# Scores and transposes in four shared banks, scores of two pairs in a row, and one written list of steps

## The chip, the cores and the metric

The kernel runs on all 8 cores of one Trainium2 chip. Each core works on one of the 8 batch items, and no core talks to another. The metric is the device time of one launch in microseconds, that of the slowest core, as the median of several runs.

## The reference

Four cross-attention layers follow each other. x is (8, 112, 256), the context (8, 375, 512); all is float32. Layers 0, 1 and 3 have 16 heads of 64 columns and are alike:

```
q = x @ Wq; k = ctx @ Wk; v = ctx @ Wv             # 256 or 512 -> 1024
logits = q k^T / 8 + col_bias                      # two token columns per mask, -20 * (1 - mask)
x = x + (softmax(logits) @ v) @ Wo + bo
```

Layer 2 normalises x by its root mean square, has 16 query heads of 16 columns over 4 key and value heads, and ends as x + out @ wo. Keys and values of every layer depend on the context alone, not on x.

## The kernel before, in words

**Work.** A core holds x for 112 rows and the transposed context. A *pair* is two heads of one layer: 8 pairs a layer, n = 0 to 31 over the layers. A *unit* is 256 columns of Wk and Wv of a big layer, so four units a layer and 12 in all. A unit gives two keys pieces (one for each of two pairs) and three values pieces (chunks of 125 context rows).

**Precision.** Float32 operands are split into a rounded high part and a low part, and a product is three fast matmul passes (`PASSES`: high x high, high x low, low x high), for keys and values in `three` (L392). ScalarE writes the high part (`copy`, L604). VectorE (`low`, L748) or GpSimd (L919) subtracts it for the low part. Only the first keys (L400), the first values (L414), queries (L450), outputs (L579) and transposes (L526) take float32 operands whole.

**A pair on its way.** `scores(n)` (L511, in layer 2 L504): for each pass, two matmuls, one for each head, each on 64 of the 128 rows (32 in layer 2), into the two banks `ps_s`. `maximum` (L791, VectorE) adds the bias, finds the row maximum and writes the scores to SBUF. `exp` (L647, ScalarE). `normalise` (L797, L801, VectorE): the reciprocal of the row sum, and the scaling where `NORM` names VectorE; `scale_probs` does it on ScalarE or GpSimd (L941) otherwise. `transpose(n)` (L526) writes 3 x 2 transposes into the two banks `ps_t`; ScalarE rounds each head's to `pT` and VectorE subtracts. `attend(n)` (L554, L543 in layer 2, L392 where the scheme is "plain") multiplies with the values into `ps_pv`; ScalarE, VectorE or GpSimd bring the result to `oT`. `output` (L579) multiplies with Wo and adds into `ps_o`. `result` (L833) adds x, and `turn` (L462) transposes the new x for the next layer.

**PSUM.** Eight banks: two for scores, two for transposes, two for pieces in turn (`ps_p`, with `RINGED`), one for attends, one for outputs. Some queries and turns use a scores bank (`SCORES_BANK`). `scores(n)` waits for the maxima of pair n-1, `transpose(n)` for the subtractions of pair n-1.

**Order.** Each engine runs through the same list `ORDER` and does its part of each step, so its place in the list is its place in that engine's queue. `order()` makes the list: for each n scores(n), transpose of one pair before, attend, output, with lags (`LAGS`), and after each step as many keys and values pieces as the digits in `FILL` say. Exponentials and scalings of a pair come one step behind its scores. The roundings of the weights of unit u are put by `split_after`. The scores of two pairs never follow each other on TensorE. SP issues the loads in a fixed order (L357 to L376). At the start TensorE runs five warm-up matmuls (L428), the first queries, one more warm-up, the matmuls of the token bias (L435), the first keys (L400), and so on.

Of the kernel before, what the change touches and what calls it, by code (L numbers as in the profile page):

```python
# [44 lines left out]
TCH = 3  # L45
# [13 lines left out]
WARM_UP, WARM_UP_AGAIN = 5, 1  # L59
# [17 lines left out]
def writes_by(layer):  # L77
# [5 lines left out]
FILL = (  # L83
# [4 lines left out]
)  # L88

QUERY_SLOTS = ((-1, -1, 0), (-1, 0, 1), (0,), (-1, 0, 3))  # L90

OUT_LATE = (1, 1, 1, 1)

NORM = (("act","dve"),("act","pool"),("dve","pool"),("dve","dve"))

ATTEND = ("dve",) * (2 * PAIRS) + ("plain",) * PAIRS + ("pool",) * (PAIRS - 2) + ("plain",) * 2

LAGS = ((1, 0), (1, 1), (1, 1), (1, 1))


def normed(engine, n, e):

    return sum(NORM[i // PAIRS][j] == engine for i in range(n + 1) for j in range(2) if (i, j) <= (n, e))

# [16 lines left out]
def order():  # L121

    fill = [piece for u in range(UNITS) for piece in
            [("keys", u, p) for p in range(2)] + [("values", u, t) for t in range(TCH)]]
    steps = []

    def step(layer, kind, *which):

        steps.append((kind, *which))
        first = {"output": writes_by(layer - 1), "scores": PAIRS * layer, "queries": 0, "queries2": 0}  # L130
        first["transpose"] = first["attend"] = first["scores"]
        count = int(FILL[layer][kind][which[-1] - first[kind] if kind in first else 0])
        steps.extend(fill[:count])
        del fill[:count]

    def output(layer, n):
        if write_of(n) != write_of(n + 1):
            step(layer, "output", write_of(n))

    for layer, (to_transpose, to_attend) in enumerate(LAGS):  # L140
        first, last = PAIRS * layer, PAIRS * (layer + 1) - 1
        lag = to_transpose + to_attend
        if layer:
            step(layer - 1, "turn", layer)
        kind = ("queries2",) if layer == 2 else ("queries", BIG[layer])
        step(layer, *kind, 0)
        for q, slot in enumerate(QUERY_SLOTS[layer], 1):
            if slot < 0:
                step(layer, *kind, q)
        for n in range(first, last + lag + 2):  # L150
            if n <= last:
                step(layer, "scores", n)
            if first <= n - to_transpose <= last:
                step(layer, "transpose", n - to_transpose)
            for q, slot in enumerate(QUERY_SLOTS[layer], 1):
                if n - first == slot:
                    step(layer, *kind, q)
            early = n > last and not OUT_LATE[layer] and n - lag <= last
            if early and n - lag - 1 >= first:
                output(layer, n - lag - 1)  # L160
            if first <= n - lag <= last:
                step(layer, "attend", n - lag)
            if not early and n - lag - 1 >= first:
                output(layer, n - lag - 1)
        if layer == 1:
            step(1, "keys2")
    assert not fill, fill
    return steps
# [5 lines left out]
assert NUMBER[("keys", 0, 1)] == NUMBER[("keys", 0, 0)] + 1  # L174

SCORES_BANK = {("keys", 0, 1): 0, ("queries", 0, 0): 1, ("queries", 1, 0): 1, ("queries2", 0): 1, ("queries", 2, 0): 1,
# [4 lines left out]
AT = {step: i for i, step in enumerate(ORDER)}  # L181
for u in range(UNITS):
# [9 lines left out]
def split_after(kind, u, last):  # L192

    lead = 7
    steps = ORDER[AT[(kind, u - 2, last)] + 1:AT[(kind, u, 0)] - lead]
    return [step for step in steps if step[0] == "attend"][:1] or steps[-1:]


SPLIT_AFTER = {(kind, u): split_after(kind, u, last)[0] for u in range(2, UNITS) for kind, last in (("keys", 1), ("values", TCH - 1))}


def program(nc, io, out):
    with ExitStack() as ctx:
# [64 lines left out]
        ps_s, ps_t, ps_p, ps_pv, ps_o = bank[0:2], bank[2:4], bank[4:6], bank[6], bank[7]  # L268
        BIAS_BANKS = (*ps_t, ps_pv)
# [12 lines left out]
        def piece_bank(m):  # L282
            if m in RINGED:
                return ps_p[RINGED.index(m) % 2]
            return ps_s[SCORES_BANK[PIECES[m]]]
# [44 lines left out]
        def _(sp):  # L330
# [26 lines left out]
            sp.dma_start(x_wq[:, 0, :, 0:S + first_quarter], io["xT_wq"]).then_inc(sems["dma_x_wq"], 16)  # L357
# [702 lines left out]
```

## Time and profile before

| | us |
|---|---|
| median of 3 runs | 222.63 |
| runs, lowest and highest | 222.17, 223.92 |
| span of the profiled execution, slowest core | 220.8 |
| spans of the 8 cores | 220.0 to 220.8 |
| TensorE busy | 209.9 |
| VectorE busy | 147.5 |
| ScalarE busy | 137.1 |
| GpSimd busy | 91.9 |

The span goes from the first to the last instruction of the core in one profiled execution; the page gives no other time for that execution. The median of the runs is 1.8 us above that span. Busy times are unions of the intervals in which an engine executes something; matmuls are pipelined, so a busy TensorE is not one at its peak, and the starts of two neighbouring matmuls say more than their durations.

### The profile page before, as it was taken

How to read it: one execution, taken by the hardware profiler on the slowest of the kernel's cores; microseconds unless marked ns; L12 is line 12 of the kernel's file. 1: busy time of each engine (PE TensorE's matmuls, PEld its weight loads, DVE VectorE, ACT ScalarE, POOL GpSimd, SP SyncE). 2: the span in 40 equal slices, each digit the busy share in tenths (PEclk: the TensorE clock that was granted, in tenths of full speed). 3: DMA queues.
4: the chain of work that ended last, by engine and by line, in shares of the span. 5: the costliest groups of instructions: out<-in, count | busy, mean ns of one | idle time of the engine just before them, and what ended most of it. 6: DMA issues, size and time to landing. Idle time of an engine off the chain costs nothing.

```text
span 220.8 us, 4262 instructions; the slowest of 8 cores (220.0 to 220.8 us)
## 1 busy us (share of the span) xinstructions
PE 209.9 (95%) x1475; PEld 186.5 (84%) x1475; DVE 147.5 (67%) x454; ACT 137.1 (62%) x345; POOL 91.9 (42%) x136
## 2 busy tenths in 40 slices
PE   4699999999999999999999998899999999999994
PEld 3558999898989999999889897779988888988782
DVE  0444379878569635566866876488898737988871
ACT  2165499665588423876948566467976624777870
POOL 2031748850428440258927563213857110035430
PEclk9999999999999999999999999999999999999999
DMA  5999642769931794012530322000000000000000
GB/s 74 285 311 333 211 145 95 229 202 285 349 116 45 206 246 171 4 37 70 174 104 0 98 95 95 0 4 0 0 3 0 1 3 0 1 3 0 0 3 21
DMA packets 8260, 22.20 MB, mean 101 GB/s; under 512 B 848, under 2 KB 3776, under 8 KB 7856
## 3 DMA queue, kind: packets, MB, share of 16 engines
q1 hardware_dynamic: 8016, 21.89, 32.4%
q8 instruction: 12, 0.20, 0.4%
q10 hardware_dynamic: 224, 0.04, 0.2%
q14 instruction: 8, 0.07, 0.1%
HBM read 21.82 MB, written 0.11 MB: 99 GB/s over the span
## 4 chain that ended last, share of the span: by engine, by line
PE 90%; DMA 3%; DVE 3%; ACT 2%; issue 1%; ACTq 0%
PE bank L392 45%; PE bank L526 11%; PE bank L511 8%; PE bank L554 6%; PE bank L579 5%; PE bank L450 5%; DMA x_wq<-in_xT_wq 3%; PE bank L400 3%; PE bank L543 3%; PE bank L504 2%; PE bank L414 1%; ACT probs L647 1%; ACT v L604 1%; PE bank L475 0%; DVE probs L791 0%
## 5 line engine op out<-in xcount | busy, mean ns | idle before, releaser
L919 POOL TENSOR_TENSOR wv_lo<-wv_raw,wv_hi 128x256 fp32r<-128x256 f32 (+1 forms) x46 | 33.8, 766 | 27.6 <-ACT wv_hi L604 27.6
L919 POOL TENSOR_TENSOR wk_lo<-wk_raw,wk_hi 128x256 fp32r<-128x256 f32 (+1 forms) x45 | 32.9, 763 | 24.2 <-ACT wk_hi L604 24.2
L392 PE MATMUL bank<-wv_hi,ctxT_hi 128*125 128x256 f32 (+1 forms) x140 | 41.9, 300 | 0.1
L392 PE MATMUL bank<-wv_lo,ctxT_hi 128*125 128x256 f32 (+1 forms) x140 | 39.7, 283 | 0.0
L392 PE MATMUL bank<-wv_hi,ctxT_lo 128*125 128x256 f32 (+1 forms) x140 | 39.7, 283 | 0.0
L647 ACT ACTIVATE probs<-probs,neg_max 112x375 f32<-112x375 f32 x64 | 38.3, 607 | 0.0
L604 ACT ACTIVATE pT<-bank 125x336 fp32r<-125x336 f32 x64 | 25.6, 449 | 15.8 <-PE bank L526 15.6
L392 PE MATMUL bank<-ctxT_hi,wk_hi 128*128 128x376 f32 x92 | 32.5, 353 | 0.0
L392 PE MATMUL bank<-ctxT_lo,wk_hi 128*128 128x376 f32 x92 | 30.8, 335 | 0.0
L392 PE MATMUL bank<-ctxT_hi,wk_lo 128*128 128x376 f32 x92 | 30.6, 333 | 0.0
L748 DVE TENSOR_TENSOR pT<-bank,pT 125x336 fp32r<-125x336 f32 x64 | 29.5, 502 | 1.3 <-ACT pT L604 1.0
L526 PEld LDWEIGHTS bank<-ident,probs 112*125 112x125 f32 x192 | 24.0, 188 | 6.5 <-issue 5.1
L941 POOL TENSOR_TENSOR probs<-probs,row_inv 112x375 f32<-112x375 f32 x16 | 13.0, 811 | 39.2 <-DVE row_inv L797 39.2
L748 DVE TENSOR_TENSOR v<-bank,v 125x256 fp32r<-125x256 f32 (+1 forms) x39 | 15.7, 408 | 20.2 <-ACT v L604 19.9
L526 PE MATMUL bank<-ident,probs 112*125 112x112 f32 x192 | 28.8, 284 | 0.1
L392 PEld LDWEIGHTS bank<-wv_hi,ctxT_hi 128*125 128x125 f32 x140 | 26.1, 186 | 0.9 <-issue 0.5
L604 ACT ACTIVATE v<-bank 125x256 fp32r<-125x256 f32 (+1 forms) x39 | 14.0, 368 | 19.9 <-PE bank L392 18.3
L392 PEld LDWEIGHTS bank<-wv_lo,ctxT_hi 128*125 128x125 f32 x140 | 26.1, 186 | 0.1
L392 PEld LDWEIGHTS bank<-wv_hi,ctxT_lo 128*125 128x125 f32 x140 | 26.0, 186 | 0.0
L748 DVE TENSOR_TENSOR kT_lo<-bank,kT_hi 128x376 fp32r<-128x376 f32 x24 | 13.2, 550 | 18.3 <-ACT kT_hi L604 18.2
L791 DVE CUSTOM_DVE_ANT_0 probs<-bank,neg_bias 112x375 f32<-112x375 f32 x48 | 24.3, 544 | 1.0 <-PE bank L511 0.8
L604 ACT ACTIVATE kT_hi<-bank 128x376 fp32r<-128x376 f32 x24 | 11.6, 483 | 20.1 <-PE bank L392 18.8
(99 smaller groups left out, 388.6 us busy)
## 6 DMA issues: line engine op xcount, KB each, us to landing
wv_raw<-in_wv SPq DMA_DIRECT2D x11, 512.0 KB, 4.5
wk_raw<-in_wk SPq DMA_DIRECT2D x11, 512.0 KB, 4.2
wo<-in_wo SPq DMA_DIRECT2D x3, 1024.0 KB, 12.6
x_wq<-in_wq SPq DMA_DIRECT2D x2, 1024.0 KB, 8.7
first<-in_ctxT_wk SPq DMA_DIRECT2D x4, 316.0 KB, 8.0
x_wq<-in_wq SPq DMA_DIRECT2D x1, 768.0 KB, 11.8
wv_raw<-in_wv_wide SPq DMA_DIRECT2D x1, 640.0 KB, 5.9
rows_in<-in_rows SPq DMA_DIRECT2D x1, 560.0 KB, 6.2
```

The source lines that it names most:

```text
L392: last = nc.tensor.matmul(dst, lhs(a, c), rhs(b, c), start=(i == 0), stop=(i == total - 1))
L450: last = nc.tensor.matmul(dst[:, p * S:(p + 1) * S], wq[:, i % 2, c, first:first + P], x[:, c, :], start=(c == 0), stop=(c == CC - 1))
L511: last = nc.tensor.matmul(ps_s[e][0:S, 0:TP], qT[a][half(e), u % QUARTERS, p, :], kT[b][half(e), u % RING, p, :], start=(a == b), stop=(a ...
L526: last = nc.tensor.transpose(ps_t[e][0:TK, t * S:(t + 1) * S], probs[:, n % HELD, e, t * TK:(t + 1) * TK], ident[0:S, 0:S])
L554: last = nc.tensor.matmul(ps_pv[:, products(e)], v[:, u % RING, t, (2 * p + e) * P:(2 * p + e + 1) * P], pT[:, n % 2, t, e].rearrange("p p ...
L579: nc.tensor.matmul(ps_o[0:S, 0:C], oT[:, w % 2, :], weights, start=first, stop=(i == PAIRS - 1)).then_inc(sems["pe_wo"], 1)
L604: return nc.scalar.activation(dst, src, ACT.Copy, scale=scale)
L647: nc.scalar.activation(probs[:, n % HELD, e, :], probs[:, n % HELD, e, :], ACT.Exp, bias=neg_max[:, n % HELD, e:e + 1], scale=-1.0, accum_ ...
L748: return nc.vector.tensor_tensor(dst, src, hi.bitcast(F32), ALU.subtract)
L791: nc.vector.tensor_tensor_reduce(out=probs[:, n % HELD, e, :], in0=ps_s[e][0:S, 0:T], in1=bias, scale=1.0, scalar=3.0e38, op0=ALU.add, op1 ...
L919: return nc.gpsimd.tensor_tensor(dst, raw, hi.bitcast(F32), ALU.subtract)
L941: nc.gpsimd.tensor_tensor(probs[:, n % HELD, e, :], probs[:, n % HELD, e, :], row_inv[:, n % HELD, e:e + 1].to_broadcast([S, T]), ALU.mult ...
```

## The change

1. The four banks of scores and transposes become one group `ps_st`. Pair n uses banks 2(n mod 2) and 2(n mod 2)+1, first for its scores and then for its transposes (`scores_bank`). `scores(n)` now waits until the subtractions of pair n-2 are done; `transpose(n)` waits for no bank.
2. `FILL`, `LAGS`, `QUERY_SLOTS`, `OUT_LATE` and `split_after` go. A text for each layer (`LAYERS`) lists the steps. S, T, A, O are scores, transpose, attend, output of a pair; E and N are its exponentials and scalings; f is the next keys or values piece, q a queries piece; k and v are the roundings of the next unit's weights; X is x plus the output bias (GpSimd); K, C and B are the first keys, the split of the context and the token bias; R and Z are result and turn; w and Y belong to the keys of layer 2. E, N, k, v, X, C and w are nothing for TensorE.
3. The engine that scales is chosen pair by pair (`SCALED_BY`). Over all 64 heads: VectorE 32 before and 41 after, GpSimd 16 and 19, ScalarE 16 and 4.
4. At the start the token bias and the first keys come before the first queries. SP loads the context's four parts with the first keys' weights before x, the weights of unit 1 before the rest of the first Wq, and those of unit 2 before the first Wo. Nine warm-up matmuls stand at the very start; the single one before the bias is gone.
5. GpSimd's part of an attend waits for its own last addition.

TensorE's steps, in the order of the change, for the end of layer 1 and the start of layer 2 (V and K with unit and piece): ... S14 S15 O11 V7.1 V7.2 A13 T14 K8.0 T15 O12 A14 K8.1 A15 O13 V8.0 O14 O15 keys2 turn2 V8.1 q0 V8.2 S16 S17 K9.0 K9.1 T16 T17 ... Before it was: ... S15 T14 A13 O12 K8.0 T15 A14 K8.1 O13 A15 O14 O15 keys2 turn2 V8.0 q0 V8.1 S16 q1 S17 V8.2 T16 ...

```diff
-FILL = (
-    {"queries": "2120", "scores": "20000000", "transpose": "12111211", "attend": "10011010", "output": "01010011", "turn": "1"},
-    {"queries": "0110", "scores": "00000020", "transpose": "21000000", "attend": "21102010", "output": "01001000", "keys2": "0", "turn": "1"},
-    {"queries2": "10", "scores": "01112000", "transpose": "00001010", "attend": "00001000", "output": "0001", "turn": "1"},
-    {"queries": "0010", "scores": "00000000", "transpose": "11000000", "attend": "00101100", "output": "00000000"},
+
+
+
+
+LAYERS = (
+    "B C v K q0 k f v S0 S1 E0 f N0 f f N1 E1 T0 q1 k f T1 f S2 E2 S3 A0 f N2 q2 N3 A1 v E3 f T2 f O0 T3 k f k f A2 S4 E4 "
+    "S5 f N4 E5 v N5 A3 f O1 X f T4 f T5 q3 f v A4 O2 S6 N6 E6 S7 k f A5 E7 N7 O3 f T6 v O4 f A6 T7 f O5 A7 O6 f O7 R f Z "
+    "v",
+    "f k q0 f q1 S0 S1 E0 N0 f q2 T0 f A0 w E1 N1 f k f O0 T1 q3 S2 E2 v S3 N2 f A1 N3 E3 f f T2 T3 f O1 S4 S5 E4 f k E5 "
+    "A2 f N4 v N5 A3 f T4 f T5 O2 X A4 S6 S7 k E6 O3 E7 N6 f f N7 A5 T6 f T7 O4 A6 f A7 O5 f O6 O7 R Y k v Z",
+    "f q0 f S0 E0 S1 E1 N0 N1 f f T0 T1 q1 A0 S2 E2 S3 N2 N3 E3 f A1 f T2 T3 f v S4 E4 S5 A2 N4 E5 N5 f A3 T4 T5 O1 O3 v "
+    "S6 S7 E6 E7 A4 N6 N7 f T6 A5 T7 A6 A7 O5 O7 R f Z k f",
+    "q0 f S0 S1 N0 X E0 N1 E1 f q1 T0 T1 q2 A0 S2 E2 S3 E3 N2 N3 A1 f T2 T3 f O0 S4 S5 E4 A2 N4 N5 O1 E5 f T4 A3 q3 T5 A4 "
+    "S6 S7 O2 E6 N6 E7 A5 N7 f T6 O3 T7 O4 A6 O5 A7 O6 O7 R",
 )
...
+SCALED_BY = (
+    "da pd dd dp pp ad pd pp",
+    "dd dd dd dd ap dd pp dp",
+    "dp ap pd dd dd pd dd dp",
+    "dp dd pd dd dd dp dd dd",
+)
+NORM = [tuple({"a": "act", "d": "dve", "p": "pool"}[letter] for letter in pair) for text in SCALED_BY for pair in text.split()]
...
+            elif letter == "K":
+                steps += [("keys", 0, 0), ("keys", 0, 1)]
+            elif letter == "q":
+                steps.append(("queries2", number) if layer == 2 else ("queries", BIG[layer], number))
+            elif letter in "kvX":
+                steps.append(({"k": "split keys", "v": "split values", "X": "base"}[letter], next(units[letter])))
+            elif letter == "O":
+                steps.append(("output", write_of(PAIRS * layer + number)))
+            elif letter in names:
+                steps.append((names[letter], PAIRS * layer + number))
+            else:
+                steps.append({"C": ("context",), "B": ("biases",), "w": ("split keys2",), "Y": ("keys2",),
+                              "R": ("result", layer), "Z": ("turn", layer + 1)}[letter])
...
+SCORES_BANK = {("queries", 0, 0): 2, ("queries", 1, 0): 1, ("queries2", 0): 1, ("queries", 2, 0): 1,
...
-        ps_s, ps_t, ps_p, ps_pv, ps_o = bank[0:2], bank[2:4], bank[4:6], bank[6], bank[7]
-        BIAS_BANKS = (*ps_t, ps_pv)
+        ps_st, ps_p, ps_pv, ps_o = bank[0:4], bank[4:6], bank[6], bank[7]
+        BIAS_BANKS = (*ps_st[0:2], ps_pv)
...
+        def scores_bank(n, e):
+
+            return ps_st[2 * (n % 2) + e]
...
-            sp.dma_start(x_wq[:, 0, :, 0:S + first_quarter], io["xT_wq"]).then_inc(sems["dma_x_wq"], 16)
             for c in range(CTC):
                 sp.dma_start(first[:, c], io["ctxT_wk"][c]).then_inc(sems[f"dma_ctx{c}"], 16)
+            sp.dma_start(x_wq[:, 0, :, 0:S + first_quarter], io["xT_wq"]).then_inc(sems["dma_x_wq"], 16)
             sp.dma_start(wv_raw[0][:], io["wv"][0]).then_inc(sems["dma_wv0"], 16)
+            unit_weights(1)
             sp.dma_start(wq[:, 0, :, first_quarter:], io["wq"][0][:, :, first_quarter:]).then_inc(sems["dma_wq0"], 16)
-            unit_weights(1)
+            unit_weights(2)
             sp.dma_start(wo[:, 0], io["wo"][0]).then_inc(sems["dma_wo0"], 16)
-            unit_weights(2)

...
-                        pe.wait_ge(sems["dve_max"], 2 * PAIRS * layer)
+                        pe.wait_ge(sems["dve_t"], 2 * PAIRS * layer)
...
-                if n:
-                    pe.wait_ge(sems["dve_max"], 2 * n)
-                else:
-                    pe.wait_ge(sems["dve_p"], NUMBER[("keys", 0, 1)] + 1)
+                if n >= 2:
+                    pe.wait_ge(sems["dve_t"], 2 * (n - 1))
+                elif n == 0:
+                    pe.wait_ge(sems["act_bias"], 2)
...
-                    engine = NORM[n // PAIRS][e]
+                    engine = NORM[n][e]
                     pe.wait_ge(sems[f"{engine}_norm"], normed(engine, n, e))
-
-                    if n:
-                        pe.wait_ge(sems["dve_t"], 2 * (n - 1) + e + 1)
-                    else:
-                        pe.wait_ge(sems["act_bias"], e + 1)
                     for t in range(TCH):
-                        last = nc.tensor.transpose(ps_t[e][0:TK, t * S:(t + 1) * S], probs[:, n % HELD, e, t * TK:(t + 1) * TK], ident[0:S, 0:S])
+                        last = nc.tensor.transpose(scores_bank(n, e)[0:TK, t * S:(t + 1) * S], probs[:, n % HELD, e, t * TK:(t + 1) * TK], ident[0:S, 0:S])
```

## Rows read from the trace of the kernel before

**Rows 1.** The page, parts 1 and 2: busy us, share, instructions; slices of granted clock.
```profile
PE 209.9 (95%) x1475; PEld 186.5 (84%) x1475; DVE 147.5 (67%) x454; ACT 137.1 (62%) x345; POOL 91.9 (42%) x136
...
PEclk9999999999999999999999999999999999999999
```

**Rows 2.** The chain of waits, in order of time: start us, us, what.
```profile
41.12 0.70 PE bank L511 x6
41.81 0.84 PE bank L526 x6
...
44.73 0.67 PE bank L554 x6
...
73.29 0.64 PE bank L526 x6
```

**Rows 3.** Timeline of TensorE: start us, us, line, operation, tiles, count.
```profile
23.63 0.28 PE L392 MATMUL bank<-wv_lo,ctxT_hi 128*125 128x256 f32 x1
23.76 0.28 PE L392 MATMUL bank<-wv_hi,ctxT_lo 128*125 128x256 f32 x1
23.97 0.43 PE L511 MATMUL bank<-kT_hi,qT_hi 64*112 64x376 f32 x2
24.23 0.33 PE L511 MATMUL bank<-kT_lo,qT_hi 64*112 64x376 f32 x2
24.40 0.33 PE L511 MATMUL bank<-kT_hi,qT_lo 64*112 64x376 f32 x2
24.66 0.44 PE L392 MATMUL bank<-ctxT_hi,wk_hi 128*128 128x376 f32 x1
```

**Rows 4.** Timeline of the first 21 us, core 7, TensorE and VectorE.
```profile
1.52 2.50 PE L428 MATMUL bank<-ident 128*128 128x128 f32 x10 [1.52 <-POOL ident L912]
...
7.61 2.05 PE L450 MATMUL bank<-x_wq 128*128 128x112 f32 x8 [3.59 <-DMA x_wq<-in_xT_wq]
...
9.40 0.33 DVE L879 SCALAR_TENSOR_TENSOR pT<-pT,is_low,probs 96x112 fp32r<-96x112 f32 x1
...
10.05 0.66 PE L435 MATMUL bank<-pT 32*112 32x376 f32 x3
...
10.64 6.52 PE L400 MATMUL bank<-first 128*128 128x376 f32 x16
...
17.10 1.15 PE L450 MATMUL bank<-x_wq 128*128 128x112 f32 x8
...
20.92 0.39 PE L392 MATMUL bank<-wv_hi,ctxT_hi 128*125 128x256 f32 x1
```

**Rows 5.** Windows of the first keys' matmuls, cores 7, then 2: busy us (count), clock, DMA.
```profile
10.60:13.10 2.50, 2.46 (x4) 1.00 0.97 286
...
8.30:12.40 4.10, 4.04 (x7) 1.00 0.99 297
```

**Rows 6.** Timeline of TensorE at the ends of layers 1 and 2, with idle before.
```profile
135.44 0.69 PE L579 MATMUL bank<-wo,oT 128*112 128x256 f32 x2 [0.88 <-DVE oT L824]
...
138.83 0.38 PE L462 MATMUL bank<-ident,xn 112*128 112x112 f32 x2 [0.66 <-DVE xn L843]
...
145.03 0.42 PE L504 MATMUL bank<-kT,qT_hi 32*112 32x376 f32 x2 [0.26 <-DVE neg_max L791]
...
177.43 0.66 PE L579 MATMUL bank<-wo,oT 128*112 128x256 f32 x2 [0.44 <-DVE oT L817]
```

**Rows 7.** Timeline of VectorE and ScalarE in layer 3: one pair's softmax and copies.
```profile
203.03 0.55 DVE L791 CUSTOM_DVE_ANT_0 probs<-bank,neg_bias 112x375 f32<-112x375 f32 x1
...
203.07 0.79 ACT L604 ACTIVATE pT<-bank 125x336 fp32r<-125x336 f32 x2 [0.88 <-PE bank L526]
...
203.56 0.92 DVE L748 TENSOR_TENSOR pT<-bank,pT 125x336 fp32r<-125x336 f32 x2
...
204.34 0.61 ACT L647 ACTIVATE probs<-probs,neg_max 112x375 f32<-112x375 f32 x1
...
205.28 0.42 DVE L801 TENSOR_SCALAR probs<-probs,row_inv 112x375 f32<-112x375 f32 x1
```

More of the change, by code:

```diff
@@ L58 @@
 PASSES = ((HI, HI), (HI, LO), (LO, HI))
-WARM_UP, WARM_UP_AGAIN = 5, 1
+WARM_UP = 9
 BIG = (0, 1, None, 2)
@@ L121, in order @@
 def order():
-    fill = [piece for u in range(UNITS) for piece in
-            [("keys", u, p) for p in range(2)] + [("values", u, t) for t in range(TCH)]]
+    fill = iter([piece for u in range(UNITS) for piece in
+                 [("keys", u, p) for p in range(2)] + [("values", u, t) for t in range(TCH)]][2:])
+    units = {"k": iter(range(1, UNITS)), "v": iter(range(UNITS)), "X": iter(range(3))}
+    names = {"S": "scores", "E": "exp", "N": "scale", "T": "transpose", "A": "attend"}
     steps = []
[L127 to L166, printed above, removed]
@@ L167, in order @@
-    assert not fill, fill
+    for layer, text in enumerate(LAYERS):
+        for word in text.split():
+            letter, number = word[0], int(word[1:] or 0)
+            if letter == "f":
+                steps.append(next(fill))
+            elif letter == "K":
[11 more added lines that the diff above has]
+                              "R": ("result", layer), "Z": ("turn", layer + 1)}[letter])
@@ L168, in order @@
+    assert next(fill, None) is None
+    assert [next(units[letter], None) for letter in "kvX"] == [None] * 3
     return steps
@@ L181 @@
 AT = {step: i for i, step in enumerate(ORDER)}
+for n in range(4 * PAIRS):
+    assert AT[("scores", n)] < AT[("exp", n)] < AT[("transpose", n)] < AT[("attend", n)] < AT[("output", write_of(n))]
+    assert n < 2 or AT[("transpose", n - 2)] < AT[("scores", n)]
 for u in range(UNITS):
@@ L189 @@
         assert AT[("attend", pair_of(u - RING, 1))] < AT[("values", u, 0)]
[L192 to L199, printed above, removed]
 def program(nc, io, out):
@@ L891, in _ @@
                         attended(step[1])
-                elif kind == "output":
-                    for layer in range(4):
-                        if step[1] + 1 == writes_by(layer):
-                            result(layer)
-                else:
-                    piece(NUMBER[step])
-                    if step == ("queries", 0, 0):
-                        split_context()
-                        split_first_weights()
-                if scored is not None:
-                    normalise(scored)
-                    scored = None
-                if kind == "scores":
-                    scored = step[1]
+                elif kind == "result":
+                    result(step[1])
+                elif kind == "context":
+                    split_context()
+                elif kind == "biases":
+                    token_bias()
+                elif step == ("split values", 0):
+                    split_first_weights()
+                elif step in NUMBER:
+                    piece(NUMBER[step])
         @block.gpsimd
@@ new lines, in _ @@
+                if kind == "scale":
+                    scale_probs(step[1])
+                elif kind == "attend":
+                    if ATTEND[step[1]] == "pool":
+                        attended(step[1])
+                elif kind == "base":
+                    if step[1] == 0:
+                        pool.wait_ge(sems["dma_rows"], 16)
+                    else:
+                        pool.wait_ge(sems["dve_acc"], BIG.index(step[1]))
+                    base(step[1], x_in if step[1] == 0 else x_after[BIG.index(step[1]) - 1][:])
+                elif kind == "split keys":
+                    keys_weights(step[1])
+                elif kind == "split values":
+                    values_weights(step[1])
+                elif kind == "split keys2":
```

132 lines of the change are left out of this document (47 added, 85 removed).

## The prediction, made blind

> **What bounds the kernel now.** I read the page's busy shares first: TensorE is busy for 95% of the span, VectorE for 67%, at a granted clock of full speed in all 40 slices [rows 1]. So the next views are about TensorE alone: what a step costs it, and where it waits. The chain of waits is nearly all TensorE, step after step, and there a transpose step takes 0.84 us right behind a scores step and 0.64 elsewhere, while scores take 0.70 and an attend step 0.67 [rows 2]. The single matmuls say why [rows 3]. Scores use tiles of 64 rows, two heads at once; every other step of layers 0, 1 and 3 uses the whole height. Passes of a scores step, once under way, start 0.17 apart (24.23 to 24.40). But the first pass starts 0.21 behind the last values matmul, the second 0.26 behind the first, and the first whole-height matmul 0.26 behind the third. The reader is to see a toll on both sides of every scores step. Last come the start, where TensorE waits for loads and runs slowly, and the few real gaps.
>
> **Merged scores steps.** Before, 32 scores steps stand alone in TensorE's stream. In the written lists each S of an even pair is followed, for TensorE, by the S of the odd one (E, N, k, v are for other engines), in all 16 places. The toll of one lone step: 0.09 on entry (0.21 against 0.12 of the values matmuls), 0.09 from first to second pass, 0.20 on the way out, which is 0.84 less 0.64 [rows 2, 3]. That is 0.38, and a merge drops one such toll: 16 x 0.38 = **-6.1**. No row shows scores behind scores. The nearest are the second and third pass of one step (other weights, same tiles, 0.17), which give the full saving; the other end is a toll at the seam as between first and second pass and on the way out, so no gain at all. I take the full saving, as a seam is what lies between two passes. The count of matmuls and columns is unchanged.
> The passes show 0.17 although each one loads new weights into the halves that the pass before uses [rows 3]. The Trainium skill, "TensorE: Matmul & The Clock Gate", section "The mechanism", holds against this that LDWEIGHTS overlaps matmuls in flight only where the row group differs; by that each of the 16 seams would keep 0.09 or more and the sum would lose 1.4. Inside a step this trace does not agree, so nothing is taken off.
>
> **The start.** Before, the first queries ran at 7.61, in the hole before the bias operands were ready at 9.40 + 0.33 = 9.73; the keys began at 10.64 and were over at 17.1, the time at which the next queries' weights also came [rows 4]. After, TensorE's list is B, K, q0. It waits for the bias operands at once, so the keys start at 9.73 + 0.59 = 10.3, a gain of 0.3; the context's loads, moved ahead of x, are then there. The queries come behind. The first keys matmuls ran 0.63 apart, later ones 0.32: four at the wide spacing on core 7, seven on core 2 [rows 5], that is for 2.5 and 4.1 us, as at the lower of the two clock levels (1.2 against 2.4 GHz) though the page's slices give full clock, and in core 7 with the query matmuls ahead since 3.0 us before (7.61 to 10.64). Four more warm-up matmuls (10 of their instructions took 2.50 [rows 4], so 18 end near 5.5) leave over 4 us idle before B. So I count the stretch at half pace from the keys: 2.5 + 3.0 = 5.5. The keys then take 16 x 0.32 + 5.5/2 = 7.8 and end at 18.1. From there q0 (0.9) and the work that stood from 17.10 to 20.92 (q1, first values, q2: 3.8) end at 22.8, against 20.92: **+1.8**. Ends: no such stretch, as if the warm-up held, gives -0.9; core 2's 4.1 + 3.0 gives +2.7. I take the value of core 7, the one whose span is longest. On SP's queue the keys' and values' weights of unit 1 pass queries' weights, which are now read only behind T0; the output weights of layer 0 move behind unit 2, whose load waits for the first values, and their first reader is O0, behind two attends and a dozen pieces. Cost 0; if O0 were late all the same, up to 1.
>
> **Layer ends.** Behind layer 1 TensorE waited 0.88 for the last head's rows [rows 6]; a values piece (12 matmuls, 1.4) now stands between A15 and O15: **-0.9**. The wait for the normalised rows (0.66) stays, as the same keys2 piece covers it. The 0.26 before the second scores of layer 2 were a wait for its only pair of banks; it now has another: **-0.3**. Behind layer 2, T23 is followed by A22 (0.67) and A23, with O18 no longer between; the other engines need half a transpose (0.3), two rounded copies (0.79) and the last subtraction (0.46) [rows 7], 1.6 against 1.3 at hand, and O19 waits as before (0.44): **+0.2**.
>
> **Shared banks and the other engines.** S(n+2) must now wait until T(n) was copied and subtracted. That takes 1.6 to 1.9 from T's start. The closest places have 1.9 to 2.1 (T9 to S11, T21 to S23, T29 to S31), the rest over 2.5. Softmax for two pairs at once is the longer chain. Take S26 S27, A25, one keys piece, T26, T27 from S26's start: four maxima of 0.55 from 0.8, four exponentials of 0.61, the last over by 3.8, its scaling 0.94 behind the start of that one and 0.42 long [rows 7], so ready at 4.6; TensorE arrives at T27's second half after 1.2 + 0.67 + 2.1 + 0.64 + 0.3 = 4.9. Tight but covered; the other doubles of layers 2 and 3 have 0 to 0.8 more, those of layers 0 and 1 over 1. The scalings move from ScalarE (16 to 4) to VectorE (32 to 41) and GpSimd (16 to 19): +9 x 0.42 = 3.8 on VectorE [rows 7] and three more on GpSimd, which is busy for 42% [rows 1]. VectorE's cover is its 33% of idle time; without it the 3.8 would be on the path. For the many tight meetings, with the roundings of weights in one queue with the exponentials, I allow 0.05 at each of 16 doubles: **+0.8**, ends 0 and 4 (0.25 at each, a late half transpose). The tail has the same steps but one order: 0. GpSimd's new wait for its own addition stalls only itself. Warm-up again lay in the hole: 0.
>
> **Sum.** -6.1 + 1.8 - 0.9 - 0.3 + 0.2 + 0.8 = -4.5. The profiled span is 220.8, so 216.3 after. The runs' median, 222.63, is 1.8 more than that span, and I carry this over: **218.1**.
>
> **Rivals.**
> 1. The early order costs less: the warm-up or the pace of other cores keeps TensorE fast. With -0.2 instead of +1.8: 216.1. For it: core 7 had only four matmuls at half pace. Against it: 4 us of idle time. Chance 0.14.
> 2. The seams give half (only one side's toll goes): -3.1 instead of -6.1, 221.1. For it: no row of such a seam. Against: 0.17 inside steps. Chance 0.10.
> 3. Merging does not do what it says, each seam keeps its whole toll: 218.1 + 6.1 = 224.2. Chance 0.04.
> 4. The other side, **slower**: the second scores of a double finds its bank still held. Place: S(n+2) behind T(n), n odd, the half transpose whose copy stands in ScalarE's queue behind the next pair's exponentials. If at 15 doubles ScalarE is one exponential (0.61) behind my walk, TensorE loses 0.5 at each: 218.1 + 7.5 = 225.6. It decides from 0.45 a double on. For it: margins of 0.0 to 0.5 in layers 2 and 3. Against: 2 us and more of margin in layers 0 and 1, and ScalarE sheds 12 scalings. Chance 0.08.
> 5. TensorE, with fewer pauses, draws a lower granted clock. Each percent of its 210 busy us lost is 2.1; four percent give 226. The granted clock was full in every slice at 95% busy [rows 1]. Chance 0.02. The Trainium skill's same page, section "Seeing it yourself", states 13/16 of the clock once three cores of a die run dense matmuls; 210 x 16/13 would be 48 us more. The trace, with eight cores at work, does not agree.
>
> **How the numbers follow.** The forecast has the remaining 0.62. A change of 1%, about what a measurement can tell from none here, is 2.2 us: faster means under 220.4. The forecast's own spread from its ends (start -2.7 to +0.9, doubles -0.8 to +3.2) is 216 to 220.8, nearly all faster (0.57 of 0.62); with rival 1 that is 0.71. Same: 0.05 + 0.10 + 0.04 (224.2 is 0.7%) = 0.19. Slower: 0.08 + 0.02 = 0.10. Range for 8 in 10: from 215.6, which takes in most of rival 1, to 222.3, which takes in rival 2 and its spread; 0.05 below and 0.14 above are left out.
>
> **What would show it.** Right: in the chain, two scores steps together near 1.2 (0.70 + 0.51) and only 16 tolls. The first keys matmul at 10.3 on the slowest core with eight or nine of them 0.63 apart; no gap behind A15. Wrong: a second S that takes 0.70, half transposes 0.2 or more apart, S waiting for a subtraction, or a granted clock under 1.00. What would upset the prediction most is a softmax chain that shows up as gaps in layers 0 and 1, where I count on cover.

## The result and the profile after

The changed kernel takes 217.70 us (median of 4 runs, 217.07 to 218.35), the one before 223.06 (222.17 to 223.92). The ratio is 0.9755, interval 0.9713 to 0.9798: 5.4 us or 2.45% faster. Forecast were 218.1 and a range of 215.6 to 222.3. In single executions of several kernels, the one before among them, some cores were granted only 0.82 to 0.94 of the clock on average and the launch took up to 10% longer; the ratios in this document leave such executions out. The span of the profiled execution fell from 220.8 to 215.3 (core 4 is now the longest), by 5.5, where the sum gave 4.5; its own time is 217.07, 1.8 above its span as assumed.

The page, parts 1 and 2, answers to [rows 1]:

```profile
PE 204.7 (95%) x1481; PEld 187.5 (87%) x1481; DVE 149.6 (69%) x463; ACT 132.1 (61%) x333; POOL 94.2 (44%) x139
...
PEclk9769999999999999999999999999999999999999
```

TensorE is still busy for 95%. It lost 5.2 busy us while the matmuls are the same but for three more in the warm-up, so the gain is in what a step costs and not in idle time (10.9 us before, 10.6 after). VectorE rose from 67 to 69%. The first slices show a clock below full.

The chain of waits, to be read with [rows 2]:

```profile
20.07 1.21 PE bank L498 x12
...
26.38 0.64 PE bank L508 x6
...
82.79 1.21 PE bank L498 x12
```

A double scores step (both pairs, 12 matmuls) in 1.21, twice, and a transpose step of 0.64: a double takes 0.70 + 0.51, and whatever comes behind it pays the exit once. The single matmuls of the first double, to be read with [rows 3]:

```profile
20.00 0.43 PE L498 MATMUL bank<-kT_hi,qT_hi 64*112 64x376 f32 x2
20.26 0.34 PE L498 MATMUL bank<-kT_lo,qT_hi 64*112 64x376 f32 x2
20.43 0.34 PE L498 MATMUL bank<-kT_hi,qT_lo 64*112 64x376 f32 x2
20.60 0.34 PE L498 MATMUL bank<-kT_hi,qT_hi 64*112 64x376 f32 x2
20.77 0.34 PE L498 MATMUL bank<-kT_lo,qT_hi 64*112 64x376 f32 x2
20.94 0.34 PE L498 MATMUL bank<-kT_hi,qT_lo 64*112 64x376 f32 x2
```

The second pair's first pass starts 0.17 behind the first pair's third (20.43 to 20.60), exactly as within a pair, and the one after it 0.17 later. This seam has no toll. All 12 doubles of the 64-row layers 0, 1 and 3 look like it but one, the last of layer 3, which took 1.34 from its first matmul to the next step, where the others took 1.21 to 1.27. The four of layer 2 are different; they come below.

For an account by layer I took, on each of the 8 cores, the starts of the first three-pass values matmul and of the three turns, and the end of the span; the stages are medians over the cores. Core 4 of the changed kernel has these marks at 21.21, 77.17, 136.10, 174.55 and 215.3, core 7 of before at 20.92, 79.63, 138.83, 179.37 and 220.8. "Work" is the sum of the steps in the stage at their pace in the stream, from matmul spacings (keys 2.06, values 1.42, of unit 5 1.77, transposes 0.65, attends 0.67, queries 0.89, outputs 0.43, scores 0.51, in layer 2 0.34, turns 0.22). "Tolls" are 0.38 for every lone or double scores step. The rest is waiting and small change.

| stage | before | after | work | tolls | rest |
|---|---|---|---|---|---|
| to the first turn | 58.73 | 55.96 | 55.4 to 54.7 | 3.0 to 1.1 | 0.3 to 0.1 |
| to the second | 59.21 | 58.93 | 54.3 to 57.1 | 3.0 to 1.5 | 1.9 to 0.3 |
| to the third | 40.50 | 38.45 | 35.2 to 33.8 | 3.0 to 1.5 | 2.2 to 3.1 |
| to the end | 41.44 | 40.69 | 33.2 to 33.2 | 3.0 to 1.5 | 5.2 to 6.0 |

The work moved between the stages, not away: over all four it is 178.1 before and 0.8 more after, as q1 and q2 (1.8) now stand behind the first mark and the first two pairs' scores (1.0) ahead of it. The rest fell by 1.6 in layer 1 and rose by 0.9 and 0.8 in layers 2 and 3: together nearly nothing. The start is the remaining part. In the timeline of core 4, to be read with [rows 4]:

```profile
1.52 3.77 PE L416 MATMUL bank<-ident 128*128 128x128 f32 x18 [1.52 <-POOL ident L878]
...
6.51 0.17 DVE L837 CAST tok<-tok_i 96x4 f32<-96x4 int32 x1 [4.60 <-DMA masks<-in_masks]
...
8.82 0.66 PE L423 MATMUL bank<-pT 32*112 32x376 f32 x3 [3.53 <-DVE pT L850]
...
9.41 8.04 PE L388 MATMUL bank<-first 128*128 128x376 f32 x16
...
17.29 1.04 PE L438 MATMUL bank<-x_wq 128*128 128x112 f32 x8
```

The masks landed at 6.5, B ran at 8.82, the keys from 9.41 to 17.3, and the first scores began at 20.0 with q1 and q2 (1.8 together) still to do: 21.8, against 20.92 before, so 0.9 dearer. Windows of TensorE show the clock (busy us, count, granted clock, DMA share, GB/s):

```profile
4.70:8.00 3.30, 0.60 (x5) 1.00 0.82 225
8.20:9.40 1.20, 0.57 (x3) 0.50 0.97 282
9.40:14.90 5.50, 5.50 (x12) 0.50 1.00 309
14.90:17.50 2.60, 2.60 (x11) 0.99 1.00 276
```

On this core the warm-up had brought TensorE to full clock at the end of its work; then it idled (0.60 busy in 3.3 us), and from 8.2 to 14.9 the granted clock is 0.50, 1.2 GHz, through nine of the keys' matmuls. On cores 0, 1, 2, 5 and 6 the trace has no record of the clock before 13.8 us and a window there reads 1.00, although the keys' matmuls are 0.63 apart as here; up to the first record the spacing tells the pace. The scores of layer 2 and the waits that are left there, to be read with [rows 6]:

```profile
136.10 0.38 PE L450 MATMUL bank<-ident,xn 112*128 112x112 f32 x2 [0.16 <-DVE xn L814]
...
138.30 1.12 PE L463 MATMUL bank<-x_wq,wq 128*128 128x112 f32 x8 [0.40 <-DVE x_wq L730]
...
140.76 0.44 PE L492 MATMUL bank<-kT,qT_hi 32*112 32x376 f32 x4
141.02 0.35 PE L492 MATMUL bank<-kT,qT_lo 32*112 32x376 f32 x4
...
155.50 0.43 PE L492 MATMUL bank<-kT,qT_hi 32*112 32x376 f32 x2
...
156.19 0.42 PE L492 MATMUL bank<-kT,qT_hi 32*112 32x376 f32 x2
...
161.21 0.91 PE L508 MATMUL bank<-ident,probs 112*125 112x112 f32 x6 [0.19 <-POOL probs L907]
...
163.26 0.43 PE L492 MATMUL bank<-kT,qT_hi 32*112 32x376 f32 x2 [0.27 <-DVE pT L719]
...
164.09 0.43 PE L492 MATMUL bank<-kT,qT_hi 32*112 32x376 f32 x2 [0.23 <-DVE pT L719]
...
169.96 0.90 PE L525 MATMUL bank<-pT,v 125*128 125x224 f32 x6 [0.37 <-DVE pT L719]
171.29 0.90 PE L525 MATMUL bank<-pT,v 125*128 125x224 f32 x6 [0.43 <-DVE oT L788]
```

In layer 2 the even pair uses rows 0 to 63 of TensorE and the odd pair rows 64 to 127, 32 for each head. Where both banks are free, the two scores steps of a double run side by side: at 140.76 the first matmuls of all four heads start within 0.02 us, and the next step starts 0.54 behind, where one lone step took 0.53 before. So it is at the second double too. In the other two, S21 (156.19) starts 0.41 and S23 (164.09) 0.56 behind the start of the last matmul ahead of it, and the doubles take 1.21 and 1.36. S22 and S23 waited for the subtractions of pairs 20 and 21, 0.27 and 0.23: the shared banks were still held, which is what the prediction named as a sign of being wrong. All 8 cores show this to within 0.03. The four doubles take 3.65 together, eight lone steps took 4.2 before. In the table, the two steps that run side by side still count as work, 0.7 too much, so the rest of layer 2 is 3.8 and not 3.1.

### The profile page after: what moved, and what is told of

Its sections match the earlier page's. It is cut to its first block, busy times and chain, and to the rows that moved or that the text cites. A ratio compares the mean times of both kernels' runs of the same rounds, so it can differ in the third digit from the quotient of the medians.

```text
span 215.3 us, 4213 instructions; the slowest of 8 cores (214.2 to 215.3 us)
## 1 busy us (share of the span) xinstructions
PE 204.7 (95%) x1481; PEld 187.5 (87%) x1481; DVE 149.6 (69%) x463; ACT 132.1 (61%) x333; POOL 94.2 (44%) x139
## 4 chain that ended last, share of the span: by engine, by line
PE 85%; DVE 7%; DMA 2%; issue 2%; ACT 1%; POOL 1%; ACTq 0%; POOLq 0%; DVEq 0%
PE bank L380 44%; PE bank L508 8%; PE bank L536 7%; PE bank L498 7%; PE bank L561 5%; PE bank L438 5%; PE bank L388 4%; DMA masks<-in_masks 2%; PE bank L525 2%; DVE pT L719 2%; PE bank L463 1%; DVE probs L762 1%; PE bank L402 1%; PE bank L492 1%; DVE v L719 1%
## 5 line engine op out<-in xcount | busy, mean ns | idle before, releaser
L885 POOL TENSOR_TENSOR wk_lo<-wk_raw,wk_hi 128x256 fp32r<-128x256 f32 (+1 forms) x45 | 32.2, 748 | 42.5 <-ACT wk_hi L586 42.5
L885 POOL TENSOR_TENSOR wv_lo<-wv_raw,wv_hi 128x256 fp32r<-128x256 f32 (+1 forms) x46 | 33.8, 768 | 35.4 <-ACT wv_hi L586 35.4
L629 ACT ACTIVATE probs<-probs,neg_max 112x375 f32<-112x375 f32 x64 | 38.2, 600 | 15.2 <-DVE neg_max L762 15.1
L380 PE MATMUL bank<-wv_hi,ctxT_hi 128*125 128x256 f32 (+1 forms) x140 | 42.5, 303 | 0.0
L719 DVE TENSOR_TENSOR pT<-bank,pT 125x336 fp32r<-125x336 f32 x64 | 28.7, 499 | 0.7 <-ACT pT L586 0.4
L586 ACT ACTIVATE pT<-bank 125x336 fp32r<-125x336 f32 x64 | 24.8, 452 | 2.5 <-PE bank L508 2.2
L508 PE MATMUL bank<-ident,probs 112*125 112x112 f32 x192 | 25.7, 273 | 0.2 <-POOL probs L907 0.2
L907 POOL TENSOR_TENSOR probs<-probs,row_inv 112x375 f32<-112x375 f32 x19 | 15.4, 818 | 22.3 <-DVE row_inv L768 22.1
L762 DVE CUSTOM_DVE_ANT_0 probs<-bank,neg_bias 112x375 f32<-112x375 f32 x48 | 23.5, 545 | 1.5 <-PE bank L498 1.4
L772 DVE TENSOR_SCALAR probs<-probs,row_inv 112x375 f32<-112x375 f32 x41 | 22.3, 543 | 1.4
```

The source lines that it names most:

```text
L380: last = nc.tensor.matmul(dst, lhs(a, c), rhs(b, c), start=(i == 0), stop=(i == total - 1))
L508: last = nc.tensor.transpose(scores_bank(n, e)[0:TK, t * S:(t + 1) * S], probs[:, n % HELD, e, t * TK:(t + 1) * TK], ident[0:S, 0:S])
L586: return nc.scalar.activation(dst, src, ACT.Copy, scale=scale)
L629: nc.scalar.activation(probs[:, n % HELD, e, :], probs[:, n % HELD, e, :], ACT.Exp, bias=neg_max[:, n % HELD, e:e + 1], scale=-1.0, accum_ ...
L719: return nc.vector.tensor_tensor(dst, src, hi.bitcast(F32), ALU.subtract)
L762: nc.vector.tensor_tensor_reduce(out=probs[:, n % HELD, e, :], in0=scores_bank(n, e)[0:S, 0:T], in1=bias, scale=1.0, scalar=3.0e38, op0=AL ...
```

## The experiments

Times of different kernels are compared through their ratios to the kernel before on the same chip, where 0.01 is 2.2 us.

**Half of the seams undone.** In `LAYERS` of layers 0 and 1:

```diff
-... v S0 S1 E0 f N0 ...      ... S2 E2 S3 A0 f ...
+... v S0 E0 f S1 N0 ...      ... S2 E2 A0 S3 f ...
```

> The changed kernel, but in layers 0 and 1 the second scores of each double stands one TensorE step behind the first, so 8 of the 16 seams are gone. Toll theory (0.38 us for each lone scores step): 8 x 0.38 = 3.0 us more than the changed kernel, 220.7 against 217.7; in the trace the steps behind the scores take 0.84 (transposes) or 0.2 more again, and no new gaps. Rival, the gain comes from the written order and the spare bank pair and not from neighbouring scores: within 0.5 of 217.7.

Measured: 221.33 us, ratio 0.9882 (0.9836 to 0.9929), which is 0.0127 or 2.8 us more than the changed kernel. Its chain of waits:

```profile
33.40 0.71 PE bank L493 x6
34.12 0.86 PE bank L531 x6
34.97 0.69 PE bank L493 x6
35.67 1.61 PE bank L375 x12
```

Scores 0.70, then an attend of 0.86 instead of 0.66; scores again, and values 1.61 instead of 1.42: the toll is back behind each of them. In layer 1, where nothing else moved over the marks, the stage grew from 58.93 to 60.44, that is 0.38 for each of four seams. Layers 2 and 3, untouched, stayed at 38.46 and 40.68.

**All seams undone.** The same in layers 2 and 3, with E and N of the second pair moved behind its scores.

> The same in all four layers, all 16 seams gone. Toll theory: 16 x 0.38 = 6.1 more than the changed kernel, 223.8, less up to 1 where the softmax of layers 2 and 3 gets more even spacing, so 222.8 to 223.8. Rival, written order: within 1 of 217.7. If split8 costs 3.0 and this one much less than 6.1, doubles in layers 2 and 3 give back part of the toll in waits.

Measured: 224.89 us, ratio 1.0056 (1.0026 to 1.0087), so 0.0301 or 6.7 us more than the changed kernel, and slower than the kernel before. The stages of layers 2 and 3 grew by 2.0 and 1.8. The doubles there do not give back part of their gain in waits, as I had allowed; undoing them costs a little more than the toll of four (1.5). For layer 2 that is a sum of unlike parts, two doubles that ran side by side and two that waited. Without its neighbours the written order, in this form, is worth nothing.

**The sharing of banks alone,** in the kernel before with its own order:

```diff
-        ps_s, ps_t, ps_p, ps_pv, ps_o = bank[0:2], bank[2:4], bank[4:6], bank[6], bank[7]
+        ps_st, ps_p, ps_pv, ps_o = bank[0:4], bank[4:6], bank[6], bank[7]
-                if n:
-                    pe.wait_ge(sems["dve_max"], 2 * n)
+                if n >= 2:
+                    pe.wait_ge(sems["dve_t"], 2 * (n - 1))
```

> The kernel before with one part of the change alone: pair n has its scores and its transposes in banks 2(n mod 2) and 2(n mod 2)+1, scores wait for the subtractions of pair n-2, and the order is that of before. Theory: the sharing itself is free and takes away only the 0.26 us wait of layer 2, 222.8 to 223.5 against 223.1 to 223.7 of before. Rival, two scores banks free early are themselves worth some us: 221 or less.

Measured: 232.35 us, ratio 1.0395 (1.0341 to 1.0449), 8.8 us slower. Neither theory had this. Layers 0, 1 and 3 are within 0.4 of the kernel before (58.71, 59.57, 41.41), but layer 2 takes 47.5 instead of 40.5. TensorE there, core 6:

```profile
151.04 0.42 PE L509 MATMUL bank<-kT,qT_hi 32*112 32x376 f32 x2 [1.78 <-DVE pT L748]
...
155.25 0.81 PE L526 MATMUL bank<-ident,probs 112*125 112x112 f32 x6
...
158.45 0.42 PE L509 MATMUL bank<-kT,qT_hi 32*112 32x376 f32 x2 [1.72 <-DVE pT L748]
```

The old order puts T(n-2) directly ahead of S(n) in layer 2 (T16 S18, T18 A17 S20). S(n) then waits 1.7 for the copy and the subtraction: the 1.6 to 1.9 that the prediction had for this way, and the mechanism of its slower rival. There is a second price. Behind such a wait the granted clock fell, on core 6 to 0.50 from 151.35 to 154.76:

```profile
152.80:156.40 3.60, 3.60 (x21) 0.73 0.00 0
```

This window of unbroken work, which starts 1.8 us behind the end of the first wait, holds part of that stretch and has 0.73 on average; the keys' matmuls are 0.31 apart at its start and 0.17 at its end. On core 6 the clock fell a second time, from 165.0 to 168.4. The waits are three, 5.2 us together, and two stretches of 3.4 us at half the clock cost 3.4: 8.6 together, where layer 2 took 8.5 more on this core (49.0 instead of 40.5). So the sharing alone is no gain; it makes doubles possible and needs an order that keeps the way of the data between T(n-2) and S(n). How much that is depends on VectorE's queue: in the changed kernel S22 and S23 stand 3 us behind T20 and T21 and still waited.

**The start.** Warm-up matmuls alone, the changed kernel has 9:

```diff
-WARM_UP = 9
+WARM_UP = 5     # then 13, then 17
```

> The changed kernel with 5 warm-up matmuls, as the kernel before had. Theory: the four extra ones are followed by more than 3 us of idle time and buy nothing, within 0.3 of 217.7. Rival, they lift the pace of the keys on most cores: 0.5 to 1 slower.

Measured: 217.97 us, ratio 0.9737 (0.9693 to 0.9781), the same as with 9. Warm-up of 13:

> The changed kernel with 13 warm-up matmuls, which end near 7.1 us and leave 1 to 3 us of idle time before the bias matmuls. Theory A: the full pace reached in the warm-up is lost again in that idle time on most cores, 217.3 to 217.7. Theory B: a shorter pause holds it, and fewer cores at the full rate at once keep the granted clock at 1.00: 215.7. Theory C: what brought the granted clock to 0.81 with 17 matmuls does so here too: 230 or more.

Measured: 217.61 us, ratio 0.9739 (0.9696 to 0.9782). On seven cores the clock rose in the warm-up and was 0.50 again under the keys; core 1 kept it, and its span is 211.8. So theory A for the kernel, B for one core. In one of the five runs, of 233.9, two cores had a mean clock of 0.87, as theory C has it. Warm-up of 17:

> The changed kernel with 17 warm-up matmuls instead of 9, so that TensorE works without a pause until about 8 us, where the token bias becomes ready. Theory (idle time ahead of the keys costs the pace): at most 4 of the 16 first keys' instructions at 0.63 instead of 8, 1.5 to 2.5 us less, 215.2 to 216.2. Rival, the pace depends on the kind of work or on chance and not on the pause: the keys still begin with 6 to 8 at 0.63, 217.7. If the warm-up overshoots, the bias matmuls start later than 9.4 on some core and up to 0.5 is given back.

Measured: 234.39 us (233.78 to 234.74) in all six runs, 11 slower than before. The cores of the profiled execution:

```profile
core 1: 212.5 us, clock 1.000
...
core 4: 232.0 us, clock 0.869
```

Six cores needed 212.1 to 215.3; cores 4 and 5 had a clock of 0.87 on average. In each of the six runs it was two cores or six. Core 4 in two windows:

```profile
20.00:60.00 40.00, 40.00 (x269) 0.81 0.44 132
174.00:214.00 40.00, 38.15 (x282) 1.00 0.00 1
```

From 13.5 to 173 us its granted clock is 0.81. No other part of the program changed. But this does not show that the warm-up brings the low clock about. Cores with a low mean clock stand in single runs of other kernels as well: one of five with 13 warm-up matmuls, one of five of the banks alone (255.4 us), one of six with the queries first and mended (240.9), and one of the many of the kernel before (245.6, two cores at 0.85). In the 30 runs of the kernels here that have the changed kernel's start unaltered there was none. So 17 go with it in six of six, by a way that no run shows. The first keys had kept their full pace on cores 1 and 3 to 7, as the theory said, and core 1 shows what that is worth: 212.5, some 2 us. In no run did all eight cores have it. The Trainium skill, "TensorE: Matmul & The Clock Gate", section "Seeing it yourself", states a clock of 13/16 for a whole die once three of its cores run dense matmuls. 13/16 is the 0.81 seen here, but in this trace it held on two cores of a die and not on their two neighbours. The same in the kernel before:

```diff
-WARM_UP, WARM_UP_AGAIN = 5, 1
+WARM_UP, WARM_UP_AGAIN = 17, 1
```

> The kernel before with 17 instead of 5 warm-up matmuls. Theory (no pause ahead of the first real work lets all cores run at the full rate at once, and then the granted clock falls to 0.81 on some): 235 or more here too, whatever the order of steps. Rival, that fall needs the changed kernel's start or its denser TensorE stream: granted clock 0.98 or more on all cores and 221 to 223.

Measured: 222.61 us, ratio 0.998 (0.9938 to 1.0022), granted clock 0.99 or more on every core. The first keys ran at full pace on all eight cores, as on core 4:

```profile
9.50:14.40 4.90, 4.86 (x16) 1.00 0.99 282
```

Sixteen instructions in 4.9 us (window of the keys' matmuls alone). Little came of it, because the next queries wait for their weights: the longest core even lost, its clock fell in that wait, and its first three-pass values began at 22.2 instead of 20.9. The fall to 0.81 was in none of these eight runs, so an early full pace alone does not bring it; the changed kernel's start goes on without that pause, and its stream behind is denser. Whether either matters stays open.

**Queries first again.** x is loaded ahead of the context's parts, and:

```diff
-    "B C v K q0 k f v S0 S1 ...
+    "q0 B C v K k f v S0 S1 ...
```

> The changed kernel with the start's order of before: x is loaded ahead of the context's parts and the first queries stand ahead of the token bias and the keys. The account of the two traces puts the new start at 0.9 us dearer than the old one. Theory (queries in the hole before the bias save their 0.9 later, and lift the pace earlier): 4 to 6 first keys' instructions at 0.63 instead of 8, 216.3 to 216.9. Rival, the loads of x ahead of the context delay the keys by as much: 217.7.

Measured: 220.02 us, ratio 0.9857 (0.9822 to 0.9893), 2.3 slower than the changed kernel. The edit did one thing more: VectorE's list now has the queries' subtraction in front of the token bias, so B ran at 9.5 to 12.4. Mended, for VectorE alone:

```diff
+            token_bias()
             for step in ORDER:
...
-                elif kind == "biases":
-                    token_bias()
```

> As q_first (x loaded and first queries issued ahead of the bias and the keys), but VectorE prepares the token bias before it takes up the first queries, as in the kernel before. In q_first its list had the queries' subtraction in front, so that the bias waited for x, the queries and their copy, and the keys began at up to 12.97. Theory: with that mended the bias is ready at 8 to 9.7, the keys begin by 10.6 and the 0.9 us that the account of the traces puts on the new start come back, 216.5 to 217.2. Rival: the loads of x ahead of the context or the lower pace of the early queries cost what the filled hole gives, 217.5 to 218.

Measured: 217.55 us, ratio 0.9753 (0.9711 to 0.9794), the same as the changed kernel. The rival held, but not for its reason:

```profile
core 0: 211.8 us, clock 0.998
...
core 2: 215.1 us, clock 0.992
...
core 5: 215.1 us, clock 0.984
```

The median core gained (first three-pass values at 19.8 instead of 20.7), and the longest did not (21.3 on core 5, against 21.2 on core 4 of the changed kernel). With q0 gone from behind the keys, the first values wait 0.5 for the keys' subtraction (core 5), which q0 had covered. On core 5 full clock came only at 15.2. Core 2 is as long and had the earliest start of all, keys at 7.85, but its clock fell to 0.50 from 17.1 to 20.5. The time is that of the core whose clock is up last, and masks that land early do not protect from that.

**Layer 2 and VectorE.** First the scalings:

```diff
+                        cols = slice(0, 8 if n // PAIRS == 2 else T)
-                        nc.vector.tensor_scalar(probs[:, n % HELD, e, :], probs[:, n % HELD, e, :], row_inv[...], None,
+                        nc.vector.tensor_scalar(probs[:, n % HELD, e, cols], probs[:, n % HELD, e, cols], row_inv[...], None,
```

> The changed kernel, in which VectorE's scalings of layer 2 (10 of its 16 heads) cover 8 of the 375 columns; the other columns stay unscaled. It takes about 10 x 0.3 to 0.9 us from VectorE, which is busy for 11.6 of the 12 us from 152 to 164. Theory (VectorE's queue is what TensorE waits for in the doubles of layer 2): waits and stretched transposes between 152 and 165 shrink from about 1.5 us to under 0.4, 216.2 to 216.7. Rival, the waits come from the shared banks or from ScalarE's exponentials: within 0.3 of 217.7.

Measured: 217.42 us, ratio 0.9735 (0.9693 to 0.9776); the stage of layer 2 fell by 0.5. VectorE stayed busy for 11.1 of 12 us, so the test was too weak for the whole stage. Yet the double S20 S21 went from 1.21 to 0.61, nearly side by side (core 3), which is the 0.5. Then the same `cols` for the maxima:

```diff
-                    nc.vector.tensor_tensor_reduce(out=probs[:, n % HELD, e, :], in0=scores_bank(n, e)[0:S, 0:T], in1=bias, ...
+                    nc.vector.tensor_tensor_reduce(out=probs[:, n % HELD, e, cols], in0=scores_bank(n, e)[0:S, cols], in1=bias[:, cols], ...
```

> The changed kernel, in which the maxima of layer 2 (16 heads) read and write 8 of the 375 columns; the other columns of the probabilities are left over from pairs before. It takes some 16 x 0.35 = 5.6 us from VectorE and shortens the way from scores to exponentials, where scale8 took little from VectorE in 152 to 164. Theory (in layer 2 TensorE waits at the end of a chain of maxima, exponentials, scalings and subtractions that is bound by VectorE): the layer shortens by 1 to 1.5 us, 216.2 to 216.7. Rival (the rest of layer 2 is its two ends, where nothing is left to hide a wait): within 0.5 of 217.7.

Measured: 216.43 us, ratio 0.9688 (0.9642 to 0.9734), 1.5 less than the changed kernel. The stage of layer 2 fell from 38.45 to 37.56. VectorE, the third pair of numbers in each window (TensorE, its weight loads, VectorE, ScalarE, GpSimd), of the changed kernel and then of this one:

```profile
152.00:164.00 12.00, 11.32 (x84) 9.50 (x82) 11.60 (x36) 9.86 (x27) 4.19 (x7) 1.00 0.01 1
```

```profile
152.00:164.00 12.00, 11.38 (x91) 9.96 (x89) 10.11 (x37) 9.67 (x28) 4.17 (x6) 1.00 0.01 1
```

11.6 of 12 us busy, then 10.1. The 0.9 is as much as the rest of this stage had grown by in the table, and it lies in the two late doubles: they take 0.57 and 0.96 instead of 1.21 and 1.36 (core 1). The 0.6 that the time fell by beyond this stage is within the two intervals. The way is seen in the chain of the changed kernel:

```profile
154.47 1.59 DVE pT L719 x4
...
156.38 0.48 DVE probs L762
...
156.93 0.46 DVE probs L762
157.40 0.46 DVE probs L762
157.87 0.46 DVE probs L762
...
161.40 0.55 DVE kT_lo L719
...
163.13 0.92 DVE pT L719 x2
```

Four subtractions, four maxima in a row, and the next subtractions; TensorE's second scores wait at their end for the bank. **The end of layer 2:**

```diff
-... A6 A7 O5 O7 R ...
+... A6 O5 A7 O7 R ...
```

> The changed kernel with one swap: in layer 2 the output of pair 5 stands again between the attends of pairs 6 and 7, as in the kernel before. Theory of the sum (the 0.2 of layer 2's end): the output takes the place of part of the wait ahead of the last attend, 0.4 before it, while the wait ahead of the last output grows by what the output there had hidden, so 0 to 0.3 less, 217.4 to 217.7. Rival: the order of the two does not matter at all, 217.7.

Measured: 217.80 us, ratio 0.974 (0.969 to 0.9789); the stage is 38.45 as without it. The waits are 0.37 and 0.43 without the swap and 0.37 and 0.44 with it; the second only moves from one side of the output to the other.

## Why the prediction was right, and where it missed

- **Merged scores steps, -6.1.** Right in mechanism and size for the 12 doubles of layers 0, 1 and 3, and near the mark for layer 2 only by luck. The seam costs nothing in the trace (0.17), layer 1 gives 0.38 a seam, and taking all 16 away costs 6.7, with an uncertainty of about 1 from the two intervals. In layer 2 two doubles gave more than was forecast, as they ran side by side (0.54 from the first matmul to the next step, where the forecast's rule, two lone steps of 0.53 less 0.09 on both sides of the seam, gives 0.88), and two gave nothing, as the second scores found the bank held (1.21 and 1.36). Together they took 3.65, by the rule 3.5. The prediction looked only at rows of 64-row scores and had neither. Rivals 2 and 3 are out.
- The rule of the Trainium skill on weight loads ("TensorE: Matmul & The Clock Gate", section "The mechanism"), by which 1.4 would have been lost, does not show in this trace either: the seam above has 0.17.
- **The start, +1.8: the step that missed, right in sign and twice too large.** It measured +0.9 between the two slowest cores. The keys took 7.9 (forecast 7.8), with nine instead of eight or nine at the lower clock. The term that was off is the moment of the bias: it was taken from core 7, where the masks landed at 7.46; on the longest core after they landed at 6.5, and B began 0.9 sooner. On the cores of the kernel before, that moment lay between 5.4 and 7.5, on those after between 5.7 and 7.1. Nor does this moment set the start alone: on core 3 it came last (7.1) and the keys began at 10.0, but the clock was full at 12.6 and not at 14.9 as on core 4, and its first three-pass values began at 20.3 instead of 21.2.
- **The warm-up.** The step from "over 4 us idle" to keys that begin slowly held in its outcome (3.5 us idle, nine matmuls at the lower clock). On cores 3, 4 and 7 the way was another: the clock had risen at the end of the warm-up and fell again.
- **Layer ends, -1.0 together.** The rest of layer 1 fell by 1.6 (forecast 0.9 for the wait behind A15); the wait for the normalised rows also shrank, from 0.66 to 0.16, where I had kept it whole: VectorE's instruction that normalises them took 0.90 beside a GpSimd instruction before and 0.48 alone after, on all 8 cores. And 0.40 came behind the turn: VectorE's list has the subtraction of layer 2's keys ahead of the turn's copy, as before, but ScalarE's copy of these keys now begins 0.55 behind the turn and not 0.14. The +0.2 of layer 2's end: the waits there are 0.80 together, against 0.44 before, but not for the reason given, as the swap that should have returned it did nothing.
- **Shared banks and VectorE, +0.8.** The rest grew by 0.9 in layer 2 and 0.8 in layer 3, so the allowance was half of it. In layer 2 the reason was VectorE, by way of the shared banks, and the walk of the chain was too kind to it: the scaling was taken at 0.42, and beside GpSimd it took 1.01. For layer 3 no run tests it. Layers 0 and 1 had their cover. This error (0.9 too little) and the one in layer 1 above (0.7 too little gained) have opposite signs and cancel by luck; what the sum is off by, 1.0, is the start.
- **Rival 4** came at two of its 15 doubles, S20 S21 and S22 S23, and not as its price says; the banks alone showed it in full with 1.7. The written list avoids it elsewhere. **Rival 5** had 0.02 and did not come in the four runs of this kernel; with eight more warm-up matmuls a low clock stood in six of six runs. Its price was for a denser stream; what brings it about is open.
- **Rival 1** (cheap start) would have a span of 214.3. Single cores are below it where the clock was up early and stayed (211.7 to 213.5, with 13 or 17 warm-up matmuls and with the queries first), and never all eight.

## What to carry to other kernels

Where small tiles and whole-height matmuls alternate, count the switches and not the matmuls: here each block of 64-row work cost 0.38 us, and pairs of blocks need only buffers for two. If two neighbours can lie on different rows, as the 32-row scores of layer 2 do, the pair costs as much as one (0.54 against 0.53), provided that both buffers are free in time. Buffers that are shared by two uses are free only in an order that keeps the way of the data (here 1.7 us of copy and subtraction, and more where that engine's queue is full) between them, so change the two together. A start is to be read on all cores, and a gain there that speeds up seven of eight is none.

## What was unexpected of the hardware

- A granted clock of 0.81 for 160 us on two cores of one trace with eight more warm-up matmuls in the first 9 us. Two or six cores had the same mean, 0.87, in all six runs of that kernel, and none had it in eight runs with the same in the kernel before.
- Two scores steps of 32-row tiles on different rows ran at the same time, 8 matmuls in 0.54.
- The clock can rise in a warm-up and be lost before the work starts: on core 4 TensorE was at full clock when its warm-up ended near 5.3, worked 0.6 of the next 3.3 us, and was at 0.50 from 8.1 on.
- Two VectorE instructions depend on GpSimd. The scaling of 112 x 375 in SBUF takes 0.42 alone and up to 1.07 beside a GpSimd instruction; over the 8 cores, 137 of them lay mostly beside GpSimd and took 0.72 on average, the other 191 0.42. The one that normalises the rows of x, also in SBUF, took 0.90 beside and 0.48 alone. The maxima and subtractions, which read PSUM, took the same either way. Timeline of VectorE, one beside GpSimd (whose scaling ran from 151.3 to 152.1) and one not:

```profile
151.32 1.01 DVE L772 TENSOR_SCALAR probs<-probs,row_inv 112x375 f32<-112x375 f32 x1
...
152.44 0.42 DVE L772 TENSOR_SCALAR probs<-probs,row_inv 112x375 f32<-112x375 f32 x1
```
